# Interacting cubes in fp32: x of the second unit loaded ahead of the stores, staging buffers moved, narrow products interleaved with full ones

### What is the reference?

```python
# inputs b x 32 x 32, W0 (32*32, 128), W1 (32*128, 128)
x = inputs; res = []
for W in (W0, W1):
    z = jnp.einsum('bhd,bmd->bhmd', inputs, x).reshape(b, n * prev, k)
    x = jnp.einsum('bpd,pj->bjd', z, W)
    res.append(x)
out = jnp.sum(jnp.concatenate(res, axis=1), axis=-1)   # b x 256
```

### Which lines change?

x of unit 1 is issued right behind x of unit 0. The stages of the four kinds of pieces move: far pieces to te, across pieces to flip2 and gram, extra pieces to v2. The across stores become four of 512 KB in place of eight of 256 KB, and the extra stores four in place of eight. The load of v1 (2 MB) is issued ahead of the across stores, and waits for the far stores. load_x waits for t2_done in place of te_done. In a round, a pair of narrow products follows every second full product, so that te is done ahead of t2; their waits, that for the copy of te of the round before among them, stand at the head of the round. VectorE makes the corners ahead of z2, and ScalarE copies te ahead of t2.

```diff
-        in_t1 = t1[:, :, :].rearrange("p (s h) n -> p s (h n)", s=16)
-        in_t2 = t2[:, :, :].rearrange("p (s h) n -> p s (h n)", s=8)
-        in_te = te[:, :, :].rearrange("p (s h) n -> p s (h n)", s=8)
-        in_gram = gram[:, :, :, :].rearrange("p c k b -> p (c k) b").rearrange("p (s h) n -> p s (h n)", s=4)
-        stages = [in_t1[:, s, :] for s in range(PIECES)] + [in_te[:, 4 + s, :] for s in range(EXTRA_ROUNDS)]
-        stages += [in_t1[:, PIECES + s, :] for s in range(4)] + [in_t2[:, s, :] for s in range(4)]
-        stages += [in_te[:, s, :] for s in range(4)] + [in_gram[:, s, :] for s in range(4)]
-
         v1 = sb("v1", [P, FIELDS, J])
         v2 = sb("v2", [P, HALF, J])
         ve = sb("ve", [P, SLOTS_EACH, J])
         flip1 = sb("flip1", [P, FIELDS, J])
         flip2 = sb("flip2", [P, HALF, J])
         moved_e = sb("moved_e", [P, SLOTS_EACH, J])
+
+        near_stage = t1[:, 0:2 * PIECES, :].rearrange("p (s h) n -> p s (h n)", s=PIECES)
+        extra_stage = v2[:, 0:HALF // 2, :].rearrange("p (s h) n -> p s (h n)", s=EXTRA_ROUNDS)
+        far_stage = te[:, :, :].rearrange("p (s h) n -> p s (h n)", s=PIECES)
+        across_stage = flip2[:, :, :].rearrange("p (s h) n -> p s (h n)", s=PIECES // 2)
+        across_flip_stage = gram[:, :, :, :].rearrange("p c k b -> p (c k) b")\
+            .rearrange("p (s h) n -> p s (h n)", s=PIECES // 2)
...
-                    sp.wait_ge(te_done, UNIT * (u - 1))
+                    sp.wait_ge(t2_done, UNIT * (u - 1))
...
+            def store_across(half):
+                sp.wait_ge(staged_copied, ACROSS + 2 * half + 2)
+                target = d_row2[half * 64:(half + 1) * 64, :, :].rearrange("(w v) h j -> (v h) w j", v=EIGHT)
+                cells = across_stage[:, 2 * half:2 * half + 2, :].rearrange("p s (w j) -> p (s w) j", j=J)
+                sp.dma_start(target, cells).then_inc(across_stored, 16)
+
+            def store_across_flips(half):
+                sp.wait_ge(staged_copied, ACROSS + PIECES // 2 + 2 * half + 2)
+                target = d_flip2[:, half * 64:(half + 1) * 64, :].rearrange("h (v w) j -> h v (w j)", v=EIGHT)
+                cells = across_flip_stage[:, 2 * half:2 * half + 2, :].rearrange("p s n -> p (s n)")
+                sp.dma_start(target, cells).then_inc(across_flip_stored, 16)
+
+            def store_extra():
+                sp.wait_ge(staged_copied, EXTRA_AT + EXTRA_ROUNDS)
+                for c in range(4):
+                    target = d_extra.rearrange("e (r c k) j -> e r c (k j)", r=EXTRA_ROUNDS, c=4)[:, :, c, :]
+                    sp.dma_start(target, extra_stage[c * 32:c * 32 + EXTRA, :, :]).then_inc(extra_stored, 16)
...
             def load_rows1():
-                sp.wait_ge(row1_stored, 16 * ROW1_STORES)
+                sp.wait_ge(near_stored, 16 * NEAR_STORES)
+                sp.wait_ge(far_stored, 16 * PIECES)
...
             def load_rows2():
-                sp.wait_ge(row2_stored, 16 * ROW2_STORES)
+                sp.wait_ge(across_stored, 16 * HALVES)
+                sp.wait_ge(extra_stored, 16 * EXTRA_STORES)
...
             load_x(0)
             clear_flips()
+            load_x(1)
             store_near_rows()
             store_near_flips()
             store_squares()
             for k in range(PIECES):
                 store_far(k)
-            for n in range(PIECES):
-                if n == PIECES // 2:
-                    for e in range(EXTRA_ROUNDS):
-                        store_extra(e)
-                store_across(n)
-            load_x(1)
+            load_rows1()
+            for half in range(HALVES):
+                store_across(half)
+            for half in range(HALVES):
+                store_across_flips(half)
+            store_extra()
             load_extra()
-            load_rows1()
             load_x(2)
             load_flips1()
             load_x(3)
...
+                corners = xs.rearrange("p (g n i) -> p g i n", g=OCT, i=4)[:, :, 0:4:3, :]
+                dve.tensor_tensor(xe[u % 2][:, groups, FIELDS:X_COLS].rearrange("p g (c n) -> p g c n", c=2),
+                                  corners, corners, ALU.mult).then_inc(ze_made, 1)
...
                 if quad == 0:
-                    act.wait_ge(row1_stored, 16 * ROW1_STORES)
-                    act.wait_ge(flip1_stored, 16 * FLIP1_STORES)
-                    act.wait_ge(square_stored, 16 * 2)
+                    act.wait_ge(near_stored, 16 * NEAR_STORES)
...
                 if o == 0:
-                    act.wait_ge(row2_stored, 16 * ROW2_STORES)
-                    act.wait_ge(extra_stored, 16 * EXTRA_STORES)
+                    act.wait_ge(far_stored, 16 * PIECES)
...
                 copy_t1(o, 1)
+                copy_te(o)
                 copy_t2(o)
-                copy_te(o)
...
                 pe.wait_ge(z1_made, Z1_OPS * (o + 1))
+                pe.wait_ge(ze_made, o + 1)
+                pe.wait_ge(xe_copied, u + 1)
+                if o >= 1:
+                    pe.wait_ge(te_copied, o)
+                else:
+                    staged_out(te_ps)
                 for side in range(2):
                     quad = 2 * o + side
                     if quad >= 3:
@@ -616,7 +621,16 @@
                         g = side * QUAD + i
                         last = pe.matmul(t1_ps[quad % 3][:, i * P:(i + 1) * P], z1[r][:, g, :], xb[u % 2][:, :, first + g, :],
                                          start=True, stop=True)
+                        if i % 2 == 0:
+                            continue
+                        column = side * 2 + i // 2
+                        for part in range(2):
+                            e = part * QUAD + column
+                            wide = pe.matmul(te_ps[part * 64:part * 64 + X_COLS, column * P:(column + 1) * P],
+                                             xe[u % 2][:, first + e, :], xb[u % 2][:, :, first + e, :],
+                                             start=True, stop=True, tile_position=(0, part * 64))
                     last.then_inc(t1_done, 1)
+                wide.then_inc(te_done, 1)
                 pe.wait_ge(z2_made, o + 1)
                 if o >= 2:
                     pe.wait_ge(t2_copied, o - 1)
@@ -629,18 +643,6 @@
                     last = pe.matmul(t2_ps[r][64:128, cols], z2[r][:, g, 64:128], xb[u % 2][:, :, first + g, 0:HALF],
                                      start=True, stop=True, tile_position=(0, 64))
                 last.then_inc(t2_done, 1)
-                pe.wait_ge(ze_made, o + 1)
-                pe.wait_ge(xe_copied, u + 1)
-                if o >= 1:
-                    pe.wait_ge(te_copied, o)
-                else:
-                    staged_out(te_ps)
-                for i in range(QUAD):
-                    for side in range(2):
-                        g = side * QUAD + i
-                        last = pe.matmul(te_ps[side * 64:side * 64 + X_COLS, i * P:(i + 1) * P], xe[u % 2][:, first + g, :],
-                                         xb[u % 2][:, :, first + g, :], start=True, stop=True, tile_position=(0, side * 64))
-                last.then_inc(te_done, 1)
...
```

More of the change, by code:

```diff
@@ L43, with weave_kernel @@
 HJ = FIELDS * J
-def rowsx_kernel(nc, x_dims, w0_turned, w0_rows, w1, out):
+def weave_kernel(nc, x_dims, w0_turned, w0_rows, w1, out):
     with ExitStack() as ctx:
@@ L120, in rowsx_kernel @@
         flips_cleared = sem("flips_cleared")
-        row1_stored = sem("row1_stored")
-        flip1_stored = sem("flip1_stored")
-        square_stored = sem("square_stored")
+        near_stored = sem("near_stored")
+        far_stored = sem("far_stored")
         extra_stored = sem("extra_stored")
-        row2_stored = sem("row2_stored")
-        flip2_stored = sem("flip2_stored")
+        across_stored = sem("across_stored")
+        across_flip_stored = sem("across_flip_stored")
         natural_done = sem("natural_done")
@@ L155, in rowsx_kernel @@
         CROSS_OPS = (1, 3, 5, 6)
-        EXTRA_STORES = 4 * EXTRA_ROUNDS
-        ROW1_STORES = FLIP1_STORES = 3 + PIECES // 2
-        ROW2_STORES = PIECES // 2
+        NEAR_STORES, EXTRA_STORES = 8, 4
         block = ctx.enter_context(nc.Block())
@@ L180, in load_w1, with near_cells @@
                 sp.dma_start(w1_sb[:, rows, :], w1[:, rows, :]).then_inc(w1_loaded[k], 16)
-            def stage(i):
-                return stages[i].rearrange("p (w j) -> p w j", j=J)
             near_rows = d_row1[0:64, :, :].rearrange("(n r) h j -> n (r h) j", n=QUARTETS)
             near_flips = d_flip1[:, 0:64, :].rearrange("h (n r) j -> h n (r j)", n=QUARTETS)
-            def near_stage(v, w, width=1):
-                cells = t1[v * FIELDS:P, 0:2 * QUARTETS, :].rearrange("p (n a) b -> p n (a b)", n=QUARTETS)
-                return cells[:, :, w * J:(w + width) * J]
+            def near_cells(v, w, width=1):
+                return near_stage[v * FIELDS:P, :, w * J:(w + width) * J]
             def clear_flips():
@@ L202, in store_near_rows @@
```

(44 more changed lines are left out.)

### Where does the old version spend its time?

One profiled execution on the slowest core, in us unless ns is written; L12 is line 12 of the kernel. 1 busy time (PEld: TensorE's weight loads), 2 busy tenths in 40 slices (PEclk: granted clock), 3 DMA queues, 4 the chain that ended last, 5 costly groups with the idle time before them and its releaser, 6 DMA issues.

```text
span 170.4 us, 3209 instructions
## 1 busy us (share of the span) xinstructions
PE 154.8 (91%) x1372; PEld 122.3 (72%) x1372; DVE 66.7 (39%) x125; ACT 55.5 (33%) x93; POOL 12.8 (8%) x19
## 2 busy tenths in 40 slices
PE   6999999941199997999999999999999999999992
PEld 5533445931199987943488888999999998888881
DVE  0919400000583939299998000057495800000000
ACT  3266666323026654620000000076665561000001
POOL 8102000000202010020002000000202000000000
PEclk9999999996569999999999999999999999999998
DMA  5985999949999999668194000001323006828001
GB/s 170 338 291 150 235 276 329 258 116 290 365 365 285 300 314 316 181 123 208 44 350 140 0 4 0 0 0 46 85 88 101 0 4 131 196 50 336 30 0 62
DMA packets 17838, 28.00 MB, mean 164 GB/s; under 512 B 1632, under 2 KB 10080, under 8 KB 17376
## 3 DMA queue, kind: packets, MB, share of 16 engines
q1 hardware_dynamic: 17824, 27.79, 54.7%
HBM read 17.30 MB, written 10.49 MB: 163 GB/s over the span
## 4 chain that ended last, share of the span: by engine, by line
PE 86%; SPq 6%; issue 2%; DMA 2%; ACT 1%; POOL 0%; POOLq 0%
PE t_ps L617 17%; PE acc_ps L652 16%; PE acc_ps L656 8%; PE t_ps L627 8%; PE te_ps L641 7%; PE acc_ps L666 4%; PE t_ps L593 3%; PE t_ps L577 3%; PE t_ps L585 3%; PE acc_ps L553 3%; PE t_ps L560 3%; SPq L221 2%; DMA xb<-x_dims 2%; PE t_ps L598 2%; PE acc_ps L663 2%
## 5 line engine op out<-in xcount | busy, mean ns | idle before, releaser
L617 PE MATMUL t_ps<-xb,z 128*128 128x128 f32 x256 | 34.1, 289 | 8.5 <-issue 8.5
L617 PEld LDWEIGHTS t_ps<-xb,z 128*128 128x128 f32 x256 | 31.5, 200 | 11.8 <-issue 11.5
L488 ACT ACTIVATE t<-t_ps 128x512 f32<-128x512 f32 x32 | 18.9, 597 | 58.3 <-PE t_ps L617 58.3
L413 DVE TENSOR_TENSOR z<-x 128x384 f32<-128x384 f32 x16 | 8.9, 554 | 64.4 <-DMA xb<-x_dims 43.5
L652 PE MATMUL acc_ps<-t,v 128*128 128x256 f32 x128 | 28.2, 381 | 0.0
L652 PEld LDWEIGHTS acc_ps<-t,v 128*128 128x128 f32 x128 | 24.2, 190 | 4.2 <-issue 1.0
L426 DVE TENSOR_TENSOR z<-x 128x1024 f32<-128x1024 f32 x16 | 19.4, 1212 | 0.0
L641 PE MATMUL te_ps<-xb,xe 128*48 128x128 f32 x256 | 16.7, 273 | 2.5 <-ACT te L504 2.5
L627 PE MATMUL t_ps<-xb,z 128*64 128x64 f32 x256 | 18.3, 225 | 0.0
L629 PE MATMUL t_ps<-xb,z 128*64 128x64 f32 x256 | 18.3, 225 | 0.0
L627 PEld LDWEIGHTS t_ps<-xb,z 128*64 128x64 f32 x256 | 16.1, 138 | 1.9
(11 more groups left out here) (67 smaller groups left out, 125.6 us busy)
## 6 DMA issues: line engine op xcount, KB each, us to landing
d_te<-te SPq DMA_DIRECT2D x4, 768.0 KB, 8.1
w_sb<-w SPq DMA_DIRECT2D x8, 256.0 KB, 5.6
x<-x_dims SPq DMA_DIRECT2D x8, 256.0 KB, 4.4
xb<-x_dims SPq DMA_DIRECT2D x32, 64.0 KB, 4.4
v<-d_row SPq DMA_DIRECT2D x1, 2048.0 KB, 8.4
gram<-d_te SPq DMA_DIRECT2D x2, 1024.0 KB, 5.9
d_row<-t SPq DMA_DIRECT2D x5, 256.0 KB, 3.3
d_flip<-t SPq DMA_DIRECT2D x5, 256.0 KB, 3.3
```

The source lines that it names most:

```text
L413: dve.tensor_tensor(near[:, :, :, 0:6].rearrange("p g n (u v) -> p g n u v", u=2), four[:, :, :, 0:2].unsqueeze(4).broadcast_to(shape), fo ...
L488: act.activation(t1[:, :, at:at + QUAD_B], t1_ps[quad % 3][:, :].rearrange("p (b h) -> p h b", h=FIELDS), ACT.Copy).then_inc(t1_copied, 1)
L617: last = pe.matmul(t1_ps[quad % 3][:, i * P:(i + 1) * P], z1[r][:, g, :], xb[u % 2][:, :, first + g, :], start=True, stop=True)
```

### How fast was the old version?

| | before |
|---|---|
| median of 3 runs | 173.2 us (172.67 to 173.59) |
| profiled execution | 172.17 us, span 170.4 us |
| granted clock, mean | 0.966 |
| PE busy | 154.8 us (91%) |
| DVE busy | 66.7 us (39%) |
| ACT busy | 55.5 us (33%) |
| DMA moved | 28.00 MB, mean 164 GB/s |

### What was predicted before the run?

The prediction took the kernel as bound by the arrival of x behind coefficient stores and loads up to the natural products, then by TensorE in the rounds of cubes. 173.2 minus 2.5 minus 0.4 gave 170.3 us, range 166.8 to 173.6.

### Faster or slower?

The edit cost 9.1% of the run time.

The changed kernel takes 188.85 us (median of 4 runs, 188.45 to 189.89) against 173.39 us for the kernel before: a ratio of 1.0914, 95% interval 1.0861 to 1.0967. The forecast was 170.3 us. The profiled execution takes 188.91 us, its span is 187.1 us, 16.7 us more than before. Here and in two of the comparisons further down one to three executions fell in a slower state of the chip (here one of the kernel before, 175.86 us); they are in the medians and ranges given, but not in the ratios.

A forecast was written before the change was run, and what follows sets the result against it.

The forecast's parts named there:

- What the interleaving is worth in the rounds: Steady rounds of 3.94 us: interleaving may hide weight loads, up to 0.2 us a round; net gain 0.03 us, 0.4 in all.
- The rival: TensorE, 16 rounds: full/narrow switching costs 0.3 us each, x no earlier; adds 4.8 us, 178.0 us; slower by over 0.5%: 0.12.
- The copy of te: Rounds: it must end before the next round starts, behind the second t1 copy, giving back most of up to 0.2 us.
- x of unit 1 loaded early: Before round 2: removes about 8.8 us of wait, mostly not reaching the end; x of units 2 and 4 about 2.5 us earlier.
- one hole in the DMA work to be filled and one opened: Loads: fewer, larger stores fill the 34 to 38 us hole, some 2.4 us; the v1 load's wait opens a new one.
- a gain of 2.5 us: Loads: x of units 2 and 4 about 2.5 us earlier; the natural additions and the first output follow.
- The clock: Round 2: first products take 3.59 us against 1.98 us later; 1.61 us counted as removed with the 7.24 us wait.

### Why was the prediction wrong?

The main cause of the measured outcome is the interleaving: it makes TensorE change eight times in a round, in place of two, between products that use the whole array and pairs of products in its column halves, and each added change costs about 0.17 us. With a stop of 0.09 us at its head that comes with it, a warm round goes from 3.94 to 5.05 us. Of the sixteen rounds of the changed kernel it tells in the last twelve; the first four end before x of unit 2 is there, and TensorE waits for it anyway. Put alone into the kernel before, the interleaving takes 187.59 us against 172.96 us; with the narrow products back in one block and the rest of the change kept, the kernel takes 175.33 us in place of 188.85 us. The traces place that difference: 8.8 us in the eight rounds behind the first output, 2.1 us in the two rounds ahead of the natural products, and 2.4 us by which round 6 starts later, behind round 4, which runs at the lower clock, and round 5.

That the form of the array counts, and not the alternation as such, was shown from both sides. A quarter of the interleaved phase is two full products and a pair of narrow ones. With each narrow pair replaced by one 96-column product in the whole array, at the same places and in the same banks (half of the narrow work is left out), a quarter took 0.67 us in place of 1.00 us; with the full products cut into two column halves instead, so that every product has that form, it took 0.66 us. With two, four and eight changes a round the round took 3.93, 4.26 and 5.05 us. The Trainium skill, TensorEngine Tiling (Array Packing), Key Properties, says that changing the tiling mode, and not just the tile, drains TensorE. The runs agree with that rule, which has no price beside it, and give the price for this kernel's fp32 products: 0.33 us for a change there and back.

Point by point:

- What the interleaving is worth in the rounds. The prediction took 0.03 us gained a round, from weight loads that hide better. This is the step that failed: 1.11 us a round was lost. Hiding had little to give. A pass is one of the two instructions of an fp32 product; a full one takes 0.112 us in an unbroken run and took 0.124 us in the kernel before. That difference, 0.012 us times 16 passes, or 0.2 us, is itself about one change a round, which interleaving repeats and doesn't take away.
- The rival. The prediction named the cost of switching between full and narrow products as the strongest way to the other side, at 0.3 us a round, and gave slower a chance of 0.12. The mechanism was the right one, the size 3.7 times too small. A row that points to the price stood in the chain of the kernel before, at the place where the full products end and the half-width ones begin:

```profile
53.92 0.20 PE t_ps L627
54.13 0.05 PE t_ps L627
```

  The first half-width product takes 0.20 us and the next step 0.05 us, so one change would be worth some 0.15 us. The runs bear that reading out: where narrow products in column halves stand ahead of the half-width ones, the first step takes 0.05 us as well. Six more changes a round give 0.9 us, and 14 us in sixteen rounds; added to 173.2 us, that is 187.6 us, and 188.85 us was measured. That this comes so near is partly luck: the round lost 1.11 us and not 0.9, and only twelve rounds counted.
- The copy of te. The prediction said that its wait at the head of the round would give back most of a gain. There was no gain to give back, but the wait is real. In the changed kernel the copy ends 0.25 us before the next round's first product, behind a stop of 0.09 us; in the kernel with all products in column halves it ends 0.26 us before, and there the profile names it: 3.0 us in 13 waits, 0.2 us in most rounds. There it kept the round at 4.00 us, where four quarters of 0.66 us and the half-width products in 0.93 us would give 3.6 us, an estimate; no run has that kernel without the wait.
- x of unit 1 loaded early. It was right that the wait of 7.24 us before round 2 goes, that most of this doesn't reach the end, and that TensorE waits before round 4 instead. It was wrong that x of units 2 and 4 would come about 2.5 us earlier: they were used at 53.40 us against 54.04 us, and at 74.72 us against 72.56 us. The prediction counted one hole in the DMA work to be filled and one opened and took the balance as a gain. In the trace SyncE stands from 28.3 to 32.2 us for the far stores before the load of v1 (share 0.53 in the window from 28 to 32 us), and the DMA engines have a second hole before the extra loads, from 44 to 48 us, share 0.62. With the load of v1 put back behind the extra loads (and the narrow products in one block), the first hole closed, one at 40 to 44 us with share 0.30 took its place, and the time was 175.96 us against 175.33 us, no difference that can be measured. By the traces, x of unit 1 covered the wait for the stores where it stood before; no run puts it back by itself.
- What the rest of the change costs without the interleaving, with the narrow products in one block: 2.7 us (ratio 1.0133, 1.0091 to 1.0176), where a gain of 2.5 us was forecast. The two profiled executions lie 3.3 us apart. The traces place 1.5 us of that at the two ends of the rounds: the half-width products are now last in a round, and what follows waits 0.75 us for their copy, before the natural products and before the second output. The other 1.75 us come before round 6, which starts at 66.81 us against 65.06 us: x of unit 3 was used 1.3 us later, and the round now waits for VectorE's corners as well, 0.4 us more. None of these was run by itself.
- The clock. The prediction counted the slow first products behind the wait, 1.61 us, as saved with it, and left out that a wait moved to round 4 is a slow round moved there. In the changed kernel the granted clock was 1.00 until 52 us, TensorE stood idle for most of 7 us, and the clock was 0.50 to 0.51 from 56 to 64 us: round 4 took 8.57 us, 3.5 us over a warm one. Before, the first round behind the idle time was 1.6 us longer. At most 2.4 us of this reached the end: with the narrow products in one block, round 6 had to wait for x of unit 3 until 66.81 us, and here it started at 69.25 us.

### What carries over to other kernels?

Before interleaving products of different shape on TensorE, count how often the form of the array changes, and look in the trace for what one change costs: the first product behind a border against the next. Multiply by the rounds in which TensorE isn't waiting for something else. Keep products of one form together, or give all of them the same form. And when a load is taken out of a queue that waits on its stores, ask what it was covering there; that last advice rests on reading these traces, not on a run.

### What did the runs show of the hardware?

At the full clock, a change of fp32 products between the whole array and its column halves costs about 0.165 us on the mean, 0.14 us into the halves and 0.19 us out of them. That is more than a full pass of 128 columns (0.112 us). Behind a change back to the whole array the weight loads start late (0.18 us idle in their queue). Products with 96 and with 128 columns of weights mix without a cost that shows: 0.22 us for two passes of the one and 0.45 us for four of the other, in the kernel that has only whole-array products there. Two column halves fed with the same 128 columns of x do as much as a whole-array product in the same time: 0.44 us for four pairs of passes, in the kernel with all products in halves, against 0.45 us.
